# Expert blocks of 128 places and six ring pieces an expert in a fused attention and top-2 expert kernel

## The diff under test

A block has 128 places instead of 256, so there are 39 blocks instead of 23. The gate-and-up step takes two of the former pieces at once: 64 matmuls of 128 columns, the weights stationary, four steps a block. The down projection has the places stationary and 512 columns of weights moving, 32 matmuls a block. An expert has six pieces of 2 MB, and piece `pc` always goes into slot `pc` of six. The accumulators and `yst` alternate between blocks; each block has one scatter of 128 rows.

```diff
-BT = 256
+BT = 128
 NBK = (2 * Q + EXPERTS * (BT - 1)) // BT
-NPIECE = 12
-NRING = 12
+NPIECE = 6
...
-        st += [("gu", b, u) for u in range(1, 8)]
+        st += [("gu", b, u) for u in range(1, 4)]
...
-            def load_piece(i):
-
-                b, pc = pieces[i]
-                if i >= NRING:
-                    ob, op = pieces[i - NRING]
-                    if op < 8:
-                        E.wait_ge(t_gu, 8 * ob + op + 1)
-                    else:
-                        E.wait_ge(t_dp, 4 * ob + op - 8 + 1)
-                sl = i % NRING
+            def load_ring(b, pc):
+
+                if b and pc < 4:
+                    E.wait_ge(t_gu, 4 * (b - 1) + pc + 1)
+                elif b:
+                    E.wait_ge(t_dp, 2 * (b - 1) + pc - 4 + 1)
                 E.indirect_dma_start(
-                    out=ring[:, sl * 4 * D:(sl + 1) * 4 * D], out_offset=None, in_=d_wsc,
+                    out=ring[:, pc * 8 * D:(pc + 1) * 8 * D], out_offset=None, in_=d_wsc,
...
-            for i in range(8, len(pieces)):
-                b, pc = pieces[i]
-                if pc == 4 and b >= 2:
-                    add_block(b - 2)
-                load_piece(i)
-            add_block(NBK - 2)
+            load_ring(0, 4)
+            load_ring(0, 5)
+            for b in range(NBK):
+
+                if b + 1 < NBK:
+                    load_ring(b + 1, 0)
+                if b:
+                    load_ring(b, 4)
+                    load_ring(b, 5)
+                if b + 1 < NBK:
+                    load_ring(b + 1, 1)
+                    load_ring(b + 1, 2)
+                if b:
+                    add_block(b - 1)
+                if b + 1 < NBK:
+                    load_ring(b + 1, 3)
             add_block(NBK - 1)
...
-                    for q in range(4):
-                        o = (n % 2) * 1024 + q * BT
-                        for c in range(DC):
-                            xo = (b % 3) * DC * BT + c * BT
-                            mm = E.matmul(psA[:, o:o + BT],
-                                          ring[:, sl * 4 * D + q * D + c * 128:sl * 4 * D + q * D + c * 128 + 128],
-                                          xtb[:, xo:xo + BT], start=(q % 2 == 0 and c == 0),
-                                          stop=(q % 2 == 1 and c == DC - 1))
+                    for s in range(2):
+                        for q in range(4):
+                            o = (n % 2) * 1024 + (q // 2) * 512 + (2 * s + q % 2) * BT
+                            for c in range(DC):
+                                xo = (b % 3) * DC * BT + c * BT
+                                wo = (u * 8 + s * 4 + q) * D + c * 128
+                                mm = E.matmul(psA[:, o:o + BT], ring[:, wo:wo + 128], xtb[:, xo:xo + BT],
+                                              start=(s == 0 and q % 2 == 0 and c == 0),
+                                              stop=(s == 1 and q % 2 == 1 and c == DC - 1))
                     mm.then_inc(t_gu, 1)
...
-                    for j in range(4):
-                        sl, i = i % NRING, i + 1
-                        E.wait_ge(d_w[sl], 16 * ((i - 1) // NRING + 1))
-                        for f in range(4):
-                            fc = 4 * j + f
-                            for tt in range(2):
-                                ho = (b % 2) * FC * BT + fc * BT + tt * 128
-                                for dh in range(2):
-                                    wo = sl * 4 * D + f * D + dh * 512
-                                    mm = E.matmul(acc[tt * 2 + dh], hidb[:, ho:ho + 128], ring[:, wo:wo + 512],
-                                                  start=(fc == 0), stop=(fc == FC - 1))
+                    for j in range(2):
+                        E.wait_ge(d_w[4 + j], 16 * (b + 1))
+                        for f in range(8):
+                            fc = 8 * j + f
+                            ho = (b % 2) * FC * BT + fc * BT
+                            for dh in range(2):
+                                wo = ((4 + j) * 8 + f) * D + dh * 512
+                                mm = E.matmul(acc[(b % 2) * 2 + dh], hidb[:, ho:ho + BT], ring[:, wo:wo + 512],
+                                              start=(fc == 0), stop=(fc == FC - 1))
                         mm.then_inc(t_dp, 1)
```

More of the change, by code:

```diff
@@ L33 @@
 NSTEP = NP * STEPS
-BT = 256
+BT = 128
 NBK = (2 * Q + EXPERTS * (BT - 1)) // BT
 NJ = Q // BT
-NPIECE = 12
-NRING = 12
+NPIECE = 6
 PAST_END = 65536.0
 PAST_ROW = 65536.0
-NPC = 12 * EXPERTS
+NSUB = 12
+NPC = NSUB * EXPERTS
 CAST_AT, CAST_EVERY = 272, 15
@@ L199, in build_program @@
     d_xnT = nc.dram_tensor("xnT", [NCH, 128, DC * 512], BF16, kind="Internal").ap()
-    d_wsc = nc.dram_tensor("wsc", [EXPERTS * 128 * NPIECE, 4 * D], BF16, kind="Internal").ap()
+    d_wsc = nc.dram_tensor("wsc", [EXPERTS * 128 * NPIECE, 8 * D], BF16, kind="Internal").ap()
     d_xno = nc.dram_tensor("xno", [Q, D], U16, kind="Internal").ap()
@@ L230, in build_program @@
         widx = sb("widx", NBK * NPIECE, I32)
-        slots = sb("slots", 4 * NBK, F32)
-        slotn = sb("slotn", 2 * NBK, F32)
-        slot_row = sb("slot_row", 2 * NBK, I32)
+        slots = sb("slots", 2 * NBK, F32)
+        slotn = sb("slotn", NBK, F32)
+        slot_row = sb("slot_row", NBK, I32)
         arena = en(nc.sbuf_tensor("arena", [128, 201024], U8))
@@ L274, in build_program @@
         eb = at("eb", NBK, F32, ro + 6912)
-        same = at("same", NBK, F32, ro + 7008)
-        ebs = at("ebs", NBK, F32, ro + 7104)
-        cmpj = at("cmpj", EXPERTS * NJ, F32, ro + 9856)
+        same = at("same", NBK, F32, ro + 7072)
+        ebs = at("ebs", NBK, F32, ro + 7232)
         cmpb = at("cmpb", NBK * EXPERTS, F32, ro + 7424)
-        tri = at("tri_s", 256, BF16, ro + 8192)
-        rcon = at("rcon", RC_N, F32, ro + 14336)
+        tri = at("tri_s", 256, BF16, ro + 8704)
+        cmpj = at("cmpj", EXPERTS * NJ, F32, ro + 9216)
+        rcon = at("rcon", RC_N, F32, ro + 12544)
         info = at("info", 4 * TQ, F32, 172608)[:].rearrange("p (t o) -> p t o", o=4)
@@ L284, in build_program @@
         xown = at("xown", 2 * XR, U16, 162816)
-        slot_in = at("slot_in", 8 * NBK, F32, 167104)
-        slot_if = at("slot_if", 6 * NBK, F32, 167936)
+        slot_in = at("slot_in", 4 * NBK, F32, 167104)
+        slot_if = at("slot_if", 3 * NBK, F32, 167936)
         wob = at("wob", DC * D, BF16, 180544)
@@ L294, in build_program @@
         ctxt = at("ctxt", 2 * D, BF16, 196928)
[L296 to L300, removed]
+        xtb = at("xtb", 3 * DC * BT, BF16, 49472)
+        hidb = at("hidb", 2 * FC * BT, BF16, 55616)
+        silb = at("silb", 2 * 512, F32, 63808)
+        yst = at("yst", 2 * D, F32, 67904)
+        ring = at("ring", NPIECE * 8 * D, BF16, 82240)
         slots3 = slots[:].rearrange("p (b o) -> p b o", o=2)
@@ L327, in build_program @@
         d_xb = [sem("d_xb%d" % i) for i in range(3)]
-        d_w = [sem("d_w%d" % i) for i in range(NRING)]
+        d_w = [sem("d_w%d" % i) for i in range(NPIECE)]
         d_yw = [sem("d_yw%d" % i) for i in range(2)]
@@ L463, in prog_sync @@
             E.wait_ge(v_ct, NP * NQB)
+            E.wait_ge(t_ca, 2 * TE)
             def load_block(b):
@@ L471, in prog_sync @@
                 if b >= 3:
-                    E.wait_ge(t_gu, 8 * (b - 2))
+                    E.wait_ge(t_gu, 4 * (b - 2))
                 load_block(b)
             for i in range(2):
-                E.wait_ge(d_yw[i], 16 * NBK)
+                E.wait_ge(d_yw[i], 16 * ((NBK + 1 - i) // 2))
         def prog_gpsimd(E):
@@ L515, in clear_slots @@
                 E.wait_ge(t_s, CLEAR_AT + CLEAR_EVERY * i + 1)
-                E.dma_start(out=d_xs.rearrange("(p n) d -> p n d", p=128)[:, 2 * i:2 * i + 2, :],
-                            in_=zero[:].unsqueeze(1).to_broadcast([128, 2, XR])).then_inc(d_z, 16)
+                E.dma_start(out=d_xs.rearrange("(p n) d -> p n d", p=128)[:, 3 * i:3 * i + 3, :],
+                            in_=zero[:].unsqueeze(1).to_broadcast([128, 3, XR])).then_inc(d_z, 16)
             def load_own(t):
@@ L531, in spread_own @@
                     E.wait_ge(v_ro, N_RO)
-                    E.wait_ge(d_z, 16 * NBK)
+                    E.wait_ge(d_z, 16 * (NBK // 3))
                     E.wait_ge(v_tk, 1)
@@ L556, in prog_gpsimd @@
                     next_weights(g // STEPS)
-                if g >= CLEAR_AT and (g - CLEAR_AT) % CLEAR_EVERY == 0 and (g - CLEAR_AT) // CLEAR_EVERY < NBK:
+                if g >= CLEAR_AT and (g - CLEAR_AT) % CLEAR_EVERY == 0 and (g - CLEAR_AT) // CLEAR_EVERY < NBK // 3:
                     clear_slots((g - CLEAR_AT) // CLEAR_EVERY)
@@ L567, in prog_gpsimd @@
                     E.wait_ge(t_s, g + 1)
-                    e, sub = k // NPIECE, k % NPIECE
+                    e, sub = k // NSUB, k % NSUB
                     if sub < 8:
@@ L574, in prog_gpsimd @@
```

(73 more changed lines are left out.)

## The computation

```python
xn = _layernorm(x)
q, k, v = (einsum('bsd,dhk->bshk', xn, W) + b for W, b in ...)
attn = softmax(einsum('bqhk,bshk->bhqs', q, k) / 8)
y = xn + einsum('bqhk,hkd->bqd', einsum('bhqs,bshk->bqhk', attn, v), Wo) + bo
att = (y - mean(y)) * rsqrt(var(y) + 1e-3) * gamma + beta

probs, idx = top_k(softmax(xn @ gate_w), 2)          # 8 experts
probs = probs / sum(probs)
gate_up = einsum('nd,edh->enh', xn, gate_up_w)       # 1024 -> 2 x 2048
hidden = silu(gate_up[..., :2048]) * gate_up[..., 2048:]
expert_out = einsum('enf,efd->end', hidden, down_w)  # 2048 -> 1024
ffn = sum of probs[j] * expert_out[idx[j]] over the two experts
return x + att + ffn
```

## The kernel as it stood

| | us |
|---|---|
| median of three runs | 3215.57 (3199.14 to 3474.91) |
| profiled execution, its own time | 3207.83 |
| its span, slowest core (2) | 3206.3 |
| spans of the eight cores | 3163.1 to 3206.3 |
| TensorE busy | 2971.8 (93%) |
| ScalarE busy | 2207.3 (69%) |
| GpSimd busy | 535.7 (17%) |
| DMA, mean | 137 GB/s |

### One profiled run, no edit

How to read it: one execution, slowest core, us unless ns; L and a number is a source line. 1 busy time by engine, 2 the same in 40 slices (tenths; PEclk the granted TensorE clock), 3 DMA queues, 4 the chain that set the end, 5 groups by cost and what they waited for, 6 DMA issues and landing times.

```text
span 3206.3 us, 82947 instructions; the slowest of 8 cores (3163.1 to 3206.3 us)
## 1 busy us (share of the span) xinstructions
PE 2971.8 (93%) x33903; PEld 1846.5 (58%) x34274; DVE 636.0 (20%) x1111; ACT 2207.3 (69%) x2481; POOL 535.7 (17%) x588
## 2 busy tenths in 40 slices
PE   5689999999999999999999988888999999999998
PEld 3455555555555555555555554444777777777776
DVE  6721111111111111111111110435111111111111
ACT  6789999999999999999999999885111111111111
POOL 1000010010010011000000010112333333333332
PEclk9799999999999999999999999999999999999999
DMA  9953446766767766656656722113747537467610
GB/s 286 288 179 110 156 109 136 163 140 140 151 143 141 159 130 151 156 125 144 150 108 141 156 77 105 60 61 102 215 80 172 143 90 173 115 158 191 141 32 2
DMA packets 150681, 439.05 MB, mean 137 GB/s; under 512 B 84656, under 2 KB 84880, under 8 KB 111792
## 3 DMA queue, kind: packets, MB, share of 16 engines
q0 software_dynamic: 75552, 267.51, 37.9%
q1 hardware_dynamic: 74768, 166.21, 17.7%
HBM read 651.15 MB, written 175.23 MB: 258 GB/s over the span
## 4 chain that ended last, share of the span: by engine, by line
PE 68%; ACT 20%; issue 6%; DVE 3%; DMA 2%; another core or an unknown queue 0%; SPq 0%; DVEq 0%; POOLq 0%; ACTq 0%; POOL 0%
PE psA L890 20%; ACT pt L969 19%; PE psB L765 14%; PE psA L747 14%; PE psB L911 5%; PE psV L677 4%; PE psK L669 3%; PE psV L911 3%; PE psK L911 2%; DMA xst<-x 2%; PE psK L673 1%; PE psV L823 1%; PE psK L823 1%; ACT xnTs L939 0%; DVE cx L1266 0%
## 5 line engine op out<-in xcount | busy, mean ns | idle before, releaser
L969 ACT ACTIVATE pt<-psA 128x1024 bf16<-128x1024 f32 x2048 | 1911.8, 1049 | 90.4 <-PE psA L747 72.8
L765 PEld LDWEIGHTS psB<-vx,pt 128*128 128x128 bf16 x16384 | 617.2, 98 | 511.5 <-issue 511.1
L765 PE MATMUL psB<-vx,pt 128*128 128x65 bf16 x16384 | 866.3, 196 | 35.7 <-DVE cx L1267 19.2
L747 PE MATMUL psA<-qt,kt 64*128 64x512 bf16 x4096 | 806.4, 389 | 81.7 <-ACT pt L969 46.8
L890 PE MATMUL psA<-xtb,ring 128*128 128x256 bf16 x5888 | 649.0, 273 | 3.1 <-issue 1.9
L890 PEld LDWEIGHTS psA<-xtb,ring 128*128 128x128 bf16 x5888 | 576.4, 98 | 76.8 <-issue 4.7
L1006 ACT ACTIVATE silb<-psA 128x512 f32<-128x512 f32 x184 | 109.9, 597 | 517.0 <-PE psA L890 480.3
L747 PEld LDWEIGHTS psA<-qt,kt 64*128 64x128 bf16 x4096 | 202.8, 93 | 436.9 <-issue 349.7
L596 POOL DMA_INDIRECT ring<-wsc,widx x276 | 275.4, 998 | 572.6 <-PE psA L890 307.7
L677 PE MATMUL psV<-wqkv,xnTs 128*128 128x128 bf16 x4096 | 366.5, 220 | 1.2 <-issue 1.2
L669 PE MATMUL psK<-xnTs,wqkv 128*128 128x512 bf16 x785 | 285.6, 400 | 19.1 <-DVE kt L1032 8.0
(11 more groups left out here) (184 smaller groups left out, 1144.2 us busy)
## 6 DMA issues: line engine op xcount, KB each, us to landing
xnTs<-xnT SPq DMA_DIRECT2D x91, 1024.0 KB
wsc<-gate_up POOLq DMA_DIRECT2D x64, 1024.0 KB, 10.9
xst<-x SPq DMA_DIRECT2D x64, 512.0 KB, 12.8
wsc<-down POOLq DMA_DIRECT2D x32, 1024.0 KB, 11.4
xnT<-xnTs SPq DMA_DIRECT2D x16, 1024.0 KB, 9.2
xs<-zero POOLq DMA_DIRECT2D x23, 528.0 KB, 4.0
xre<-x SPq DMA_DIRECT2D x16, 512.0 KB
out<-outst POOLq DMA_DIRECT2D x16, 512.0 KB, 3.3
```

The source lines that it names most:

```text
L747: mm = E.matmul(psA[:, o:o + 512], kt[p % 2][hh * 64:hh * 64 + 64, kc * 128:(kc + 1) * 128], qt_[p % 2][hh * 64:hh * 64 + 64, qb * 512:(qb ...
L765: mm = E.matmul(psB[:, hh * 512 + j * 65:hh * 512 + j * 65 + 65], pt[:, po:po + 128], vx[p % 2][:, vo:vo + 65], start=(kc == 0 and j == 0) ...
L969: E.activation(pt[:, (g % 4) * 1024:(g % 4 + 1) * 1024], psA[:, (g % 2) * 1024:(g % 2 + 1) * 1024], AF.Exp, bias=EXP_BIAS, scale=0.125).th ...
```

## A guess before measuring

TensorE, busy almost without a gap in the expert stage, was taken to set the end: 3208 - 132 (matmuls) - 3 (tail) + 30 (changes of expert), about 3105 us; predicted 3108, range 3065 to 3175.

## Timing with the edit

Faster: a run takes 2.9% less time than it did.

The changed kernel takes 3108.24 us (median of four; 3102.63 to 3128.14) against 3207.61 us before: a ratio of 0.9711, with a 95% interval of 0.9675 to 0.9747. In some executions, as in one of the four of the kernel before (3474.91 us), the cores of one die run slower at a lower granted clock; the ratios here leave those out, and where a median mixes them in, the ratio and the profiled execution are what to read.

A forecast was written before the change was run, and what follows sets the result against it.

The forecast's parts named there:

- fewer places on TensorE: Expert stage: 39 blocks of 128 instead of 23 of 256 cut TensorE's matmuls from 967 to about 835 us, 132 less.
- a shorter tail: End of the kernel: evictions and the scatter shrink with the block, and the tail saves some 3 us.
- waits for weights at the changes of expert: Expert stage, seven changes of expert: TensorE waits 3 to 5 us at each, 30 us in all.
- a matmul of 128 columns would come every 56 ns: Gate-and-up: 9984 matmuls of 128, each with its own weights, start about 56 ns apart, 559 to 570 us together.
- the give-back: Changes of expert: all 12.6 MB must come within a block of 21 us instead of 42, costing 30 us in all.
- The estimate from a rate of 250 to 300 GB/s: Changes of expert: at 300 GB/s the last piece lands about when TensorE wants it; at 250, some 7 us late.
- The strongest case against: Changes of expert: loads at 135 GB/s, TensorE waits some 45 us at each of seven, about 3390 us; slower: 0.11.

## Review

### Why the prediction held, and which of its terms were off

The outcome, 3108 us against 3208, was forecast at 3108. The sum behind it was fewer places on TensorE (-132 us), a shorter tail (-3), and waits for weights at the changes of expert (+30); it adds up to 3103, 105 us less than before.

The main cause of the gain is the number of places: 39 blocks of 128 are 4992 places, 23 of 256 are 5888. Three blocks of 256 left out of the old kernel, with nothing else changed, gave a ratio of 0.9673, as much as the whole change (0.9711), and shortened one core's expert stage from 980.7 to 859.9 us. That a matmul of 128 columns would come every 56 ns was right; without waits a block of 128 takes 21.3 us and one of 256 takes 41.8, so 39 x 21.3 against 23 x 41.8 is 830 for 961, 131 us less, where the forecast had 132. The small block has no further part in it: it costs 0.166 us a place, the large one 0.163.

The mechanism of the give-back was right as well, and its size was too small: "3 to 5 us a change, 30 us in all". On the slowest core TensorE waits 26.5 us for weights at the changes, and with the weights loaded once its expert stage falls by 38 us. The step that the estimate left out is the clock: after a wait of 5.3 us the granted clock stood at 0.50 for 4 us, and six such stretches cost this core 11.0 us. The estimate from a rate of 250 to 300 GB/s was good for the waits alone; in the full stretches of the changed kernel core 3 moves about 300 GB/s. The cores differ more than was said, 859 to 904 us of stage.

A term was missing altogether: the entry of the stage. The first block's down projection wants its two pieces after one gate-and-up block of 14 us instead of 28, and they are issued only when the last output tiles are through. From the first gate-and-up matmul to the first down eviction the changed form, with the weights loaded once, takes 42.8 us, some 18 more than its matmuls need (four steps and one of 3.6 us, and 6.9 us of down projection); before, it took 54.2, 8 or 9 more than they need. That is another 9 us given back; 5.7 us of it are a wait for weights, of which the old kernel has none there. The shorter tail did not show either: from the start of the last down eviction to the end, core 3 took 8.8 us before and 9.7 after, where 3 us less were forecast.

So the expert stage of core 3 shrank from 980.7 to 899.5 us, 81 us, where the sum had 105; the loads (8), the entry (9) and the tail (4) are 21 of the 24 missing. That the total was met all the same comes from a part that nobody changed: the slowest core entered the expert stage at 2227.2 us before and at 2205.6 us after. Over ten kernels with the same attention ahead of it, cores 2 and 3 entered between 2192 and 2227 us, so this looks like the scatter of single executions and no gain of the change. By the ratio of 0.9711 the gain is 93 us, where the single executions show 101 and the forecast of 3108 had 100. The right total is in part luck: a give-back that was put too small, against a starting execution that was slow to enter the stage.

The strongest case against, the next expert coming in at 135 GB/s, was not met here, but it was no idle fear. The ring of six pieces of 2 MB put alone into the old kernel made it slower, at a ratio of 1.0583: the engines were full at 76 to 112 GB/s at changes of expert, and one core waited 101 us for weights. The prediction saw the risk in the shorter block and none in the merging of the pieces; the runs show the merging to be dear by itself, and cheap only together with the smaller blocks. With the transposing loads of places left out it took 3185 us and did not wait for weights at all; with each load in two halves issued half a block apart the ratio fell to 1.009. But issuing the loads of two small blocks together in the changed kernel cost nothing (0.9722), so the amount asked for at once is not the whole cause. Why exactly the small blocks escape stays open.

### What to carry to other kernels

Where a padded block size sets how much a saturated engine computes, count the places first: here three blocks of 23, 13% of the places, were worth 112 us of 3208, and a smaller block paid even with twice the weight loads for each place, as matmuls of 128 columns, each with a weight load of its own, still came every 56 ns. What a smaller block takes away is the time in which the next weights can come, so price the waits together with the half clock that follows them (here 11.0 us beside 26.5). And when two changes come together, time each alone: fewer places in the old form were worth -3%, the merged pieces in the old blocks +6%, and the two halves together came to -3%, so their effects did not add.

### What the runs showed of the hardware that was not expected

- DMA engines can be full and move a quarter of what they do otherwise. Beside transposing loads, weight packets of 16 KB went at 64 to 112 GB/s with a share of 0.86 to 1.21, against 291 and 296 GB/s at 1.01 and 1.02 at the same point with smaller blocks; transposing packets of 256 bytes took 0.22 us instead of 0.018. "DMA: Bandwidth & Descriptors" in the Trainium skill (Rules for kernel authors) says that a transpose next to ordinary DMAs needs nothing, in a rule against corrupted data. In time it was dear here: the ring of six alone took 3384 us with the transposing loads and 3185 us without those after the third block.
- The granted clock of TensorE fell to 0.50 at a wait of 5.3 us and came back after 4 us of work at that level. Of the other waits for weights on that core those of 2.6 to 4.3 us, most of them with a shorter one some us ahead, were followed by the same; one of 0.6 us was not.
- With the same loads on every core, rates differ by core: in stretches of 20 us with a DMA share of 1.01 or more core 5 of the changed kernel got 333 to 368 GB/s and core 3 289 to 318 (once 348), and their waits for weights from the first block on were 14.8 and 34.0 us.
